# First dense pass moved into the adjacency build, in half chunks, with node-by-node means

## The edit

The staging buffers become 14; seven lie in memory that `hn` and `row` use later, the build's operands for that being done by then. While the groups of one half chunk (7 groups) are built, TensorE runs the first dense pass over the other half straight from its staging buffers, 50 matmuls of 224 columns spread over 7 groups. ScalarE copies each half sum out. The last half runs after the last group. TensorE's chunk loop is written out rather than looped. Own terms (x plus bias plus h times a matrix, and h times the other matrix) are made in the build, a few blocks a chunk, through PSUM bank 7. The degree of each node is turned into a column by 25 small matmuls after the flag. l0p and l0o have one term less each; the division by the degree is done per block of nodes, with a per-partition scalar, in l0p, l0o and l3o.

```diff
-SS = GC // 2
+SS = GC
-AGG = {"l0a": 0, "l0b": 1, "l2a": 2, "l2b": 3, "l3a": 4}
+AGG = {"l0b": 0, "l2a": 1, "l2b": 2, "l3a": 3}
+HG = GC // 2
+HC2 = HG * GD
...
+        stages = [ring_b[:, b0[0]:b0[0] + HG * SB], hr[:, :].bitcast(U8)[:, 0:HG * SB]]
+        stage = [stages[z // HG][:, z % HG * SB:(z % HG + 1) * SB] for z in range(SS)]
+        staged = [z.bitcast(F8).rearrange("p (z k c d) -> p k c z d", z=HG, k=KM, d=GD) for z in stages]
...
+            def half_sum(i, second, part, n):
+
+                side = 1 - second
+                bank = 5 + side
+                terms = [(b, r) for b in range(NB) for r in range(2)]
+                if part == 0:
+                    pe.wait_ge(S("half_used"), n)
+                for b, r in terms[part * len(terms) // HG:(part + 1) * len(terms) // HG]:
+                    t = mm(ps[:, bank, 0:HC2].rearrange("p (g d) -> p g d", d=GD), op[:, b, r, :], staged[side][:, UNTYPED, b],
+                           start=(b == 0 and r == 0), stop=(b == HB and r == 1), skip_group_check=True)
+                if part == HG - 1:
+                    t.then_inc(S("half_mm"), 1)
+
+            def own_terms(hT, xb, n, at, out):
+
+                if out:
+                    mm(ps[:, 7, at:at + n * D].rearrange("p (b d) -> p b d", d=D), ident[:, :], xb, start=True, stop=False, skip_group_check=True)
+                    mm(ps[:, 7, at:at + n * D].rearrange("p (b d) -> p b d", d=D), ones[0:1, :],
+                       biasb[0:1, BL2, :].unsqueeze(1).broadcast_to([1, n, D]), start=False, stop=False, skip_group_check=True)
+                for b in range(n):
+                    t = mm(ps[:, 7, at + b * D:at + (b + 1) * D], hT[:, b * P:(b + 1) * P], mw[:, MXO if out else MX, :],
+                           start=not out, stop=True, skip_group_check=True)
+                t.then_inc(S("x_mm"), 1)
...
             def columns(i, first=False):
...
+                    if gr >= HG or not first:
+                        half_sum(i, gr // HG, gr % HG, 2 * i + gr // HG)
+                    if not first and gr in (2, 8):
+                        pe.wait_ge(S("x_used"), i * 2 - int(gr == 2))
+                        own_terms(T0[:, (i - 1) * 4 * P:i * 4 * P], x_nm[:, 4 * i - 4:4 * i, :], 4, 0, gr == 2)
...
-            columns(0, True)
-            with pe.Fori(1, NCH) as i:
-                columns(i)
+            for i in range(NCH):
+                columns(i, i == 0)
+            pe.wait_ge(S("stage_ready"), NG * GQ + 2)
+            for part in range(HG):
+                half_sum(NCH, 0, part, 2 * NCH)
+            pe.wait_ge(S("half_used"), 2 * NCH + 1)
...
+            def node_degrees(deg):
+
+                for b in range(NB):
+                    t = mm(ps[:, 5, b:b + 1], deg[0:1, b * P:(b + 1) * P], ones[0:1, 0:1], start=True, stop=True)
+                t.then_inc(S("degn_mm"), 1)
...
-            untyped("l0a", in_halves("ln_op", 2))
-            pe.wait_ge(S("tr_copied"), NQ)
-            project("l0p", posted(1), lambda b: [(blk(T0)(b), mw[:, MX, :]), (blk(T2)(b), mw[:, MA, :])])
+            general("l0a", 2)
+            pe.wait_ge(S("t_pads"), 1)
+            pe.wait_ge(S("x_used"), 2 * NCH - 1)
+            project("l0p", lambda q: pe.wait_ge(S("half_used"), 2 * NCH + 2), lambda b: [(blk(T1)(b), mw[:, MA, :])])
             untyped("l0b", in_quads("q_op", 0))
-            blocks("l0o", posted(2), lambda b: [
-                (blk(T1)(b), ident[:, :]), (blk(T2)(b), mw[:, MAO, :]), (blk(T0)(b), mw[:, MXO, :])])
+            blocks("l0o", posted(1), lambda b: [(blk(T2)(b), ident[:, :]), (blk(T1)(b), mw[:, MAO, :])])
...
+            def half_copy(n, side, to):
+
+                act.wait_ge(S("half_mm"), n + 1)
+                act.sem_inc(S("act_passed"), 1)
+                A(to, ps[:, 5 + side, 0:HC2], ACT.Copy, scale=UNIT).then_inc(S("half_used"), 1)
...
-            post("l0a", row, unit=UNIT, to=T2)
-            product(0)
+            def scaled_sum(b0, n, to, by, p3, rest):
+
+                for b in range(n):
+                    t = v.scalar_tensor_tensor(out=to[:, b0 + b, :], in0=p3[:, b, :], scalar=by[:, b0 + b:b0 + b + 1], in1=rest[:, b0 + b, :],
+                                               op0=ALU.mult, op1=ALU.add)
+                return t
...
+            product(0, lambda b0, n, p3: scaled_sum(b0, n, hn, rdeg_nm, p3, hT))
...
+            add_mean = lambda q, n, b0, p3: scaled_sum(b0, n, x_nm, rdeg_nm, p3, x_nm)
...
-            post("l3a", T3, unit=UNIT)
+            post("l3a", None, unit=UNIT)
```

More of the change, by code:

```diff
@@ L120, in build @@
         x_nm = sb("x_nm", [P, NB, D], F32)
-        hn = sb("hn", [P, NB, D], F32)
+        hr = sb("hr", [P, NP + NT], F32)
+        hn = hr[:, 0:NP].rearrange("p (b d) -> p b d", d=D)
+        row = hr[:, NP:NP + NT]
         op = sb("op", [P, NB, 2, D], F16)
@@ L136, in build @@
         crow16 = cnt[:, :].bitcast(U16)[:, 0:KM * NW].rearrange("p (k w) -> p k w", k=KM)
-        row = sb("row", [P, NT], F32)
         deg_nm = sb("deg_nm", [P, NB], F32)
@@ L198, in build @@
         SB = OC * GD
-        stage = [ring_b[:, b0[0] + z * SB:b0[0] + (z + 1) * SB] for z in range(SS)]
+        stages = [ring_b[:, b0[0]:b0[0] + HG * SB], hr[:, :].bitcast(U8)[:, 0:HG * SB]]
+        stage = [stages[z // HG][:, z % HG * SB:(z % HG + 1) * SB] for z in range(SS)]
+        staged = [z.bitcast(F8).rearrange("p (z k c d) -> p k c z d", z=HG, k=KM, d=GD) for z in stages]
+        degrow = T2[0:1, :]
         stage16 = [z.bitcast(U16).rearrange("p (c w) -> p c w", w=GW) for z in stage]
@@ L278, in general @@
                         sp.sem_inc(S("g_rows"), 1)
-                        for k in range(types):
+                        for k in range(types if name != "l0a" else 0):
                             sp.wait_ge(S("g_evac"), GP[name] + k + 1)
@@ L282, in general @@
                                          ).then_inc(S("g_sums"), 16)
-                            sp.wait_ge(S("g_sums"), 16 * (GP[name] + k))
+                            sp.wait_ge(S("g_sums"), 16 * (GP[name] + k - 1))
             def piece(k, c, slot, sem):
@@ L290, in piece @@
                     sp.dma_start(ringf[:, slot:slot + 1, :], sums[k % KT, c].rearrange("c p d -> p c d")).then_inc(S(sem), 16)
+            sp.wait_ge(S("half_mm"), 2 * NCH)
             general("count", [("adjacency_out", 1)])
@@ L316, in _ @@
             general("l0a", [("ln_op", 2), ("g_row_used", NCH)])
-            untyped("l0a")
             general("l0b", [("q_op", NQ)])
             untyped("l0b")
-            sp.wait_ge(S("ag_mm0"), 1 + 2 * (NCH // 2 + 1))
-            sp.wait_ge(S("ag_mm1"), 1 + 2 * (NCH // 2))
+            sp.wait_ge(S("ag_mm0"), 1 + (NCH // 2 + 1))
+            sp.wait_ge(S("ag_mm1"), 1 + (NCH // 2))
             for step in range(NSTEP):
@@ L399, in _ @@
             with pool.If(fast < 1):
[L400 to L404, removed]
+                general(GCALL)
         @block.tensor
@@ L486, in columns @@
                     pe.wait_ge(S("oh_ready"), i * GC + gr + 1)
+                    if first and gr == HG:
+                        pe.wait_ge(S("ln_op"), 2)
                     for w in range(GW):
@@ L502, in columns @@
                        kw[:, bass.ds(i * (GC * GW) + gr * GW, GW), :, 0], start=True, stop=True).then_inc(S("cnt_mm"), 1)
+                    if gr >= HG or not first:
[3 more added lines that the diff above has]
+                        own_terms(T0[:, (i - 1) * 4 * P:i * 4 * P], x_nm[:, 4 * i - 4:4 * i, :], 4, 0, gr == 2)
+                    if first and gr == GC - 1:
+                        pe.wait_ge(S("tr_copied"), NQ)
+                        pe.wait_ge(S("bias_copied"), 1)
+                        pe.wait_ge(S("mw"), 1)
+                        own_terms(T0[:, HB * P:NP], x_nm[:, HB:NB, :], 1, 0, True)
+                        own_terms(T0[:, HB * P:NP], x_nm[:, HB:NB, :], 1, P, False)
                     if first and gr < NQ:
@@ L546, in _ @@
             pe.wait_ge(S("cnt_used"), NCH * GC // CGR + 1)
+            pe.wait_ge(S("half_used"), 2 * NCH + 2)
             general("count", 1)
@@ L556, in general_row @@
                        ).then_inc(S("g_row_mm"), 1)
+            def node_degrees(deg):
+                for b in range(NB):
+                    t = mm(ps[:, 5, b:b + 1], deg[0:1, b * P:(b + 1) * P], ones[0:1, 0:1], start=True, stop=True)
+                t.then_inc(S("degn_mm"), 1)
             with pe.If(fast < 1):
                 general_row("g_row_used", ones[0:1, :])
-                for b in range(NB):
-                    t = mm(ps[:, 5, b:b + 1], cnt[0:1, b * P:(b + 1) * P], ones[0:1, 0:1], start=True, stop=True)
-                t.then_inc(S("g_degn"), 1)
+                node_degrees(cnt)
+            with pe.Else():
+                pe.wait_ge(S("degrow"), NCH)
+                pe.wait_ge(S("t_pads"), 1)
+                node_degrees(degrow)
             def accumulate(bank, slot, sem, ready={}):
@@ L720, in _ @@
```

(97 more changed lines are left out.)

## The computation

```python
edge_index = jnp.stack([src, dst])
deg = jnp.maximum(jax.ops.segment_sum(jnp.ones(dst.shape, jnp.float32), dst, num_segments=3125), 1.0)
def _sage_conv(x, edge_index, W_l, b_l, W_r):
    agg = _seg_mean(x[src], dst, x.shape[0])     # sum over edges / max(count, 1)
    return agg @ W_l + b_l + x @ W_r
h = jnp.maximum(_layernorm(x, axis=-1), 0.0)
x = x + _sage_conv(_sage_conv(h, ...), ...)      # layer 0
...                                              # layer 1: gated, 3 steps, 4 edge types; layer 2: gcn
h = jnp.maximum(_layernorm(x, axis=-1), 0.0)
x = x + (segment_sum((h / deg)[src], dst) / deg) @ L3_W.T + L3_b
```

## Baseline

| what | value |
|---|---|
| time, median of 3 (lowest to highest) | 1820.22 us (1818.33 to 1821.52) |
| the profiled execution's own time | 1818.86 us |
| its span | 1817.1 us |
| busy: TensorE, weight loads, VectorE, ScalarE | 1576.2, 914.4, 630.8, 347.2 us |
| dense-pass matmuls (line 571), all 17 passes | 1117.0 us, 5831 matmuls |
| mask matmuls (line 493) | 164.1 us, 1568 matmuls |
| granted clock from 200 to 250 us (build), from 400 to 440 us (l0a) | 0.50, 1.00 |

### One profiled run, no edit

How to read it: one execution, slowest core, us unless ns; L and a number is a source line. 1 busy time by engine, 2 the same in 40 slices (tenths; PEclk the granted TensorE clock), 3 DMA queues, 4 the chain that set the end, 5 groups by cost and what they waited for, 6 DMA issues and landing times.

```text
span 1817.1 us, 24648 instructions
## 1 busy us (share of the span) xinstructions
PE 1576.2 (87%) x8793; PEld 914.4 (50%) x8793; DVE 630.8 (35%) x1220; ACT 347.2 (19%) x497; POOL 30.9 (2%) x40
## 2 busy tenths in 40 slices
PE   1366666669988999999999999999999999799887
PEld 0255555535564555555555555545555557445444
DVE  4899999924548100000100000010000004415331
ACT  0366666600003111111101000010000001201000
POOL 2300000000000000000000000000000000000000
PEclk9665555579997999999999999999999999899989
DMA  6235555543341333333233333323333330133322
GB/s 164 70 100 154 153 153 153 152 147 146 133 165 64 130 129 131 136 133 131 96 127 126 128 129 133 135 107 127 126 126 126 126 127 0 64 124 129 127 95 99
DMA packets 132977, 223.66 MB, mean 123 GB/s; under 512 B 59251, under 2 KB 115306, under 8 KB 117694
## 3 DMA queue, kind: packets, MB, share of 16 engines
q1 hardware_dynamic: 125856, 213.97, 34.5%
q0 software_dynamic: 1568, 5.82, 1.1%
q10 hardware_dynamic: 5502, 3.19, 0.7%
HBM read 180.80 MB, written 42.14 MB: 123 GB/s over the span
## 4 chain that ended last, share of the span: by engine, by line
PE 81%; DVE 7%; issue 5%; ACT 4%; ACTq 2%; DMA 1%; DVEq 1%; SPq 0%
PE ps L571 61%; PE ps L493 6%; PE ps L679 3%; ACT ring L844 3%; DVE hn L985 1%; PE ps L610 1%; ACTq L745 1%; PE ps L689 1%; PE ps L688 1%; PE ps L684 1%; PE ps L687 1%; PE ps L683 1%; PE ps L685 1%; DVE ring L1112 1%; PE ps L635 1%
## 5 line engine op out<-in xcount | busy, mean ns | idle before, releaser
L571 PE MATMUL ps<-ring,op 128*128 128x448 fp8e4 x5831 | 1117.0, 354 | 27.5 <-DVE op L994 12.7
L571 PEld LDWEIGHTS ps<-ring,op 128*128 128x128 f16 x5831 | 572.6, 98 | 572.5 <-issue 36.4
L1359 DVE TENSOR_TENSOR tmp<-ps,T 128x448 f32<-128x448 f32 x21 | 13.1, 625 | 750.9 <-PE ps L679 750.9
L493 PE MATMUL ps<-ring 128*128 128x104 f16 x1568 | 164.1, 273 | 97.5 <-ACT ring L844 86.1
L493 PEld LDWEIGHTS ps<-ring 128*128 128x128 f16 x1568 | 141.1, 123 | 117.0 <-ACT ring L844 96.9
L844 ACT ACTIVATE ring<-ps 128x832 uint16<-128x832 f32 x196 | 159.3, 864 | 102.0 <-PE ps L493 102.0
L891 ACT ACTIVATE tmp<-ps 128x448 f32<-128x448 f32 x84 | 45.5, 541 | 545.7 <-PE ps L571 545.7
L1114 DVE TENSOR_TENSOR ring<-iota,tmp 128x2048 f16<-128x2048 f16 x98 | 119.5, 1220 | 0.0
L1122 DVE TENSOR_TENSOR ring<-ring,T 128x1664 f16<-128x1664 f16 x98 | 100.5, 1026 | 13.6 <-DVE ring L1117 1.9
L679 PE MATMUL ps<-tmp,WT 128*128 128x448 f32 x168 | 66.6, 539 | 0.0
L895 ACT ACTIVATE tmp<-ps,brz 128x448 f32<-128x448 f32 x21 | 13.3, 634 | 271.6 <-PE ps L687 271.6
(11 more groups left out here) (224 smaller groups left out, 939.5 us busy)
## 6 DMA issues: line engine op xcount, KB each, us to landing
ring<-adjacency SPq DMA_DIRECT2D x119, 1400.0 KB, 6.0
adjacency<-ring SPq DMA_DIRECT2D x98, 384.0 KB, 2.7
adjacency<-ring SPq DMA_DIRECT2D x196, 8.0 KB, 2.3
out<-x_nm SPq DMA_DIRECT2D x1, 1536.0 KB
T<-in_dst SPq DMA_DIRECT2D x1, 390.6 KB
T<-in_src SPq DMA_DIRECT2D x1, 390.6 KB
T<-in_edge_type SPq DMA_DIRECT2D x1, 390.6 KB
packed_edges<-T SPq DMA_DIRECT2D x1, 390.6 KB
```

Source lines behind the costliest of these rows:

```text
L493: t = mm(ps[:, q * 2 + w % QW // 4, at:at + OC].rearrange("p (k c two) -> p k c two", k=KM, two=2), ohp[:, s, w, :], oho[:, s, w, :, :, :] ...
L571: t = mm(ps[:, bank, 0:CH].rearrange("p (g d) -> p g d", d=GD), op[:, b, r, :], ring8[:, slot, b], start=(b == 0 and r == 0), stop=(b == HB))
```

## Measured

Faster: a run takes 2.9% less time than it did.

The kernel takes 1768.97 us (median of 4 runs, 1763.75 to 1769.28) against 1819.69 us before: 50.7 us less, a ratio of 0.9714 with a 95% interval of 0.9694 to 0.9734. A second set of runs gave 0.9725 (0.9708 to 0.9741). The forecast was 1768 us. The execution whose trace is shown took 1763.75 us, the shortest of the four; its span, 1761.4 us, is 55.7 us under the span before. The other three runs were 5.0 to 5.5 us longer, and no trace of such a run exists.

The account below looks back on a forecast made before the run. The prediction took VectorE's masks to bound the build and TensorE's dense passes the rest. It summed 1820 - 71 + 10 + 6 = 1765, rounded up to 1768 us, with 8 chances in 10 between 1748 and 1797 us.

Parts of the forecast that it names:

- Half sums at 105 ns, clock rising to full: In the build: half matmuls at 105 ns, 0.75 us a group, with TensorE's granted clock following its busier state to 1.00.
- other way out: Build stays at clock 0.50: half matmuls 187 ns, TensorE over 3.4 us a group, ending about 1827 us; slower given 0.05.
- TensorE level with VectorE at 2.7 us a group, so 10 us of growth: In the build: TensorE needs 2.7 us a group, level with VectorE; 10 us of growth charged.
- Own terms 1.9 us a chunk: In the build: own terms add about 1.9 us per chunk of 14 groups on TensorE.
- 25 degree matmuls, 3 us: Behind the build, after the flag: 25 degree matmuls take 3 us.
- Chain of the projection about 13 us, half hidden: Behind the build: projection's chain through ScalarE takes about 13 us, half hidden under the second pass's first chunk.
- not 71: From the build's end: the second pass starts about 71 us earlier than before, measured against that end.
- 3 us more in the first output blocks and 3 us in the last: In the output blocks: scaling node by node adds about 3 us to the first and 3 us to the last.
- The sum: Whole kernel: 1820 - 71 + 10 + 6 = 1765, rounded up to 1768 us for waits not seen.

## Review

### Why the prediction was right, and which steps were not

**What caused the gain.** The first dense pass left the path. Put back behind the build, with everything else of the change kept, it took 66.5 us there, and the kernel 1838.4 us: 69.4 us more than the changed kernel, and slower than before the change (1819.5 us). In the build before, TensorE had stood idle for over a third of the time (busy 31.85 of 50 us) while VectorE, making the masks, worked on without waiting for any other engine, and the pass's 650 half matmuls of the build, about 0.1 us each, went into that idle time. The end of the idle time is put down mostly to ScalarE's copies out of PSUM; lines of the kernel before, from 150 to 250 us:

```profile
L493 PE MATMUL ps<-ring 128*128 128x104 f16 x598 | 62.7, 274 | 35.5 <-ACT ring L844 33.3 <-DVE ring L1122 2.1
L1114 DVE TENSOR_TENSOR ring<-iota,tmp 128x2048 f16<-128x2048 f16 x38 | 46.3, 1219 | 0.0
```

The copy came only some 0.1 us behind the mask: in the group whose matmuls began at 199.89 us the mask was ready at 199.76 us and the copy at 199.87 us. So ScalarE's copies, which wait for TensorE in turn, stand close to the limit too; no run separates the two.

**Half sums at 105 ns, clock rising to full: right.** They came at about 100 ns, and the clock stood at 1.00 from 110 us to the end of the build instead of 0.50. With the half sums taken out it was 0.60 from 200 to 300 us. The other way out that the forecast named, a build of 3.4 us a group at half clock, did not occur.

**TensorE level with VectorE at 2.7 us a group, so 10 us of growth: right total, wrong reason, which is luck.** The terms of the forecast (1.9 us of TensorE as before, 0.75 for the half sums, 0.14 for the own terms) make 2.8 us and not 2.7. It added busy times, which contain the last matmul's latency (16 mask matmuls show as 1.67 us but follow each other in 1.50). A plain group needs only about 2.2 us of TensorE (with the half sums issued twice it took 2.89 us, 0.70 of it the second round) against 2.68 us of VectorE: with the own terms left out, the build ended at 366.8 us, where it had ended before the change. The whole growth of 9.2 us is the first of two bursts of own terms in each chunk, 3.0 us in one lump, for which VectorE waited 8.8 us in all.

**Own terms 1.9 us a chunk: mis-sized.** They take 3.9 us (3.0 and 0.9). An fp32 matmul is two PE records here, and the forecast's 1.9 us is about what one record for each matmul would give. A row of the kernel before, of the old projection's 50 fp32 matmuls, shows 100 records in 11.3 us, so 226 ns a matmul:

```profile
L635 PE MATMUL ps<-mw,T 128*128 128x128 f32 x100 | 11.3, 275 | 0.0
```

**25 degree matmuls, 3 us: the step that failed most.** The forecast put the 25 small matmuls that turn the degrees into a column at 0.12 us each. They take 10.8 us, 432 ns each: two records of 216 ns, with one moving column each. Their weight loads fill the stretch (10.7 of the 10.8 us), and the granted clock was 0.50 in it, from 384.1 to 394.9 us. With the own terms left out of the build, the clock was still 1.00 when the first of them ran, and 18 records took 2 us, 111 ns each; so the second record and the lower clock account for about a factor of two each. The lower clock is not simply that of an idle engine: there it fell while these matmuls kept TensorE busy without a gap (0.54 from 377 to 379 us, then 0.50), though the wait ahead of them was about as long (2.9 us, against 3.0). Issuing the matmuls twice moved the second pass by 9.3 us, so they stand on the path. A load of one partition is hardly cheaper than one of 128: in the build, a 1x128 fp32 weight load took 182 ns and a 128x128 one 191 ns. The Trainium skill's page "TensorE: Matmul & The Clock Gate", section "LDWEIGHTS (loading the stationary operand)", states the same, that a load's time goes by its columns and not by its contraction rows. The trace agrees with that rule, 182 ns against 191 ns. The lines of the changed kernel, groups (busy us, mean ns; idle before), first of the degree matmuls, then of the build:

```profile
L604 PE MATMUL ps<-ones,T 1*128 1x1 f32 x50 | 10.8, 347 | 3.0 <-DVE T L1216 3.0
L604 PEld LDWEIGHTS ps<-ones,T 1*128 1x128 f32 x50 | 10.7, 327 | 3.1 <-issue 3.1
```

```profile
L501 PEld LDWEIGHTS ps<-x_nm,ident 128*128 128x128 f32 x4 | 0.6, 191 | 0.0
L502 PEld LDWEIGHTS ps<-biasb,ones 1*128 1x128 f32 x4 | 0.6, 182 | 1.5 <-issue 1.5
```

**Chain of the projection about 13 us, half hidden: nearly.** VectorE's part took 12.2 us (398.50 to 410.72), with 4.2 us of it, a third, under the second pass's first chunk; 3.6 us of small VectorE operations stand ahead of it, behind the degree matmuls. With the degree matmuls this made the second pass 60.6 us earlier against the end of the build, not 71.

**3 us more in the first output blocks and 3 us in the last: the first has the wrong sign.** From the second pass's start to layer 1's first dense matmul the kernel got 2.6 us shorter. Before, TensorE set the pace in those blocks: three fp32 matmuls took 0.67 us a block, 2.67 us for four blocks. Two are left, 1.8 us for four, and VectorE, with its longer scaled sums and the statistics, now sets the pace at 2.06 us for four. The forecast charged VectorE's longer sums in full, as if VectorE had been the limit before as well. The last blocks cost 2.4 us more, near the forecast.

**The sum.** 9.2 - 60.6 - 2.6 - 4.1 + 2.4 makes the 55.7 us between the traces. The 10 us lost on the degree matmuls and the chain were met by 6 us in the first blocks and 4 us behind them that were not forecast, so by luck the total came out nearer than its terms. The 4 us lie in pieces of at most 1.3 us between the starts of the later passes, and no run shows their cause. In the forecast's other way out, the build at half clock, the same terms add up to 1830 us and not to its 1827. The 5 us by which most runs of the changed kernel exceed its traced ones remain unexplained; no trace shows them.

### What to carry to other kernels

When one engine waits for another through a long stretch, look for work of its own from elsewhere whose inputs pass by there anyway, and compare it with the slack of one turn, sized by the starts of successive instructions and not by busy time. What overran the slack here was one lump of 3.0 us a chunk, not the pass of 67 us; whether spreading the lump wins its 9 us back was not run. Small matmuls between a flag and the work that hangs on it are priced by their weight loads and their records, and at the lower clock too, since here both took the price from 3 us to 10.8.

### What the runs showed of the hardware

The 16 mask matmuls of 104 columns take 1.50 us from first start to the next operation's at a granted clock of 0.50 as at 1.00, so the doubled clock gave the masks nothing, while fp32 own terms fell from 416 to 283 ns a record between a clock of 0.60 and 1.00. More work on TensorE made its other work there cheaper: with the half sums in, the build ended 8.6 us earlier than with only the own terms in it.
